# Relational graph convolution on one core: the 809-edge rows in transfers of 80 and 9 rows and seven iterations, sums ahead of adding up

### What does this kernel compute?

```
h = relu(layernorm(x))
out = h @ W_root + bias
for r in range(8):
    m = (edge_type == r)
    msg = h[src] @ W[r] * m[:, None]
    agg, cnt = segment_sum(msg, dst), segment_sum(m, dst)
    out = out + agg / maximum(cnt, 1)[:, None]
return x + out
```

### What does the change do?

The 89 full rows of 809 edges are loaded in two transfers, of 80 and of 9 rows, for each of dst, type and src. The conversion of the long parts' src to float moves from VectorE to ScalarE. LONG_B's steps go three to an iteration from iteration 8, over seven iterations, and what comes after them three iterations later. GpSimd's wait for the second half of LONG_B's words moves from its first group to its second, that for the first half stays. The row-by-row fetches start at block 14. In end() TensorE sums a group ahead of each adding up or relations that stood before it, and VectorE makes the last onehots and adds the last groups ahead of the finished blocks' sums.

```diff
--- before.py
+++ after.py
@@ -61,6 +61,8 @@
 GALL = TILES // GT
 VGROUPS = (ITERS - 1) * GROUPS + 2
 G0 = VGROUPS - GALL
+LONG_CUTS = (0, LONG_B.rows // 16 * 16, LONG_B.rows - 1)
+EDGE_LOADS = 3 + len(LONG_CUTS)
 LAST_ROW = E - LONG_B.first_edge - (LONG_B.rows - 1) * LONG_B.width
 LAG = 2
 ENDG = (ITERS - 1) * GROUPS - G0
@@ -78,7 +80,7 @@
 LOADS = 6
 FETCHED = (209 - G0, 264 - G0)
 FETCH = 16
-FETCH_FROM = 11
+FETCH_FROM = 14
 FETCH_TO = 46
 CH = BLOCKS // LOADS
 BLK_CUTS = (0, BLK // 16 * 16, BLK)
@@ -139,10 +141,12 @@
 PART_GROUPS = [0] + [v.first_group for v in LONGS]
 WORDS = [(0, 0), (1, 0), (2, 0), (2, 1)]
 PART_WORDS = [1, 2, 4]
-WORDS_IN = [None, 7, 12, 13]
-LOOPS_IN = [None, 7, 13]
+PART_OF_GROUP = {LONG_A.first_group: 2, LONG_B.first_group: 3, LONG_B.first_group + 1: 4}
+WORDS_IN = [None, 7, 15, 16]
+LOOPS_IN = [None, 7, 16]
 LONG_FROM = [3, 8]
-STATICS = 17
+LONG_PACE = [(0, 1, 2, 2, 0), (0, 1, 1, 1, 0)]
+STATICS = 20
 CHECKS = 4 * len(PART_GROUPS) + 6 + len(LONGS)
 WORDS_W = max([RC] + [v.rows * GT for v in LONGS])
 RAW_TILES = ceil(E / P)
@@ -454,9 +458,11 @@
                 sp.dma_start(first_i[WHOLE:RC, a, 0:w], rows_of(v, WHOLE * P, RC - WHOLE, w, RAW)).then_inc(done, 16)
                 w = LONG_A.width + more
                 sp.dma_start(long_i[0][:, a, 0:w], rows_of(v, LONG_A.first_edge, LONG_A.rows, w, LONG_A.width)).then_inc(done, 16)
-                w, rows = LONG_B.width + more, LONG_B.rows - 1
-                sp.dma_start(long_i[1][0:rows, a, 0:w], rows_of(v, LONG_B.first_edge, rows, w, LONG_B.width)).then_inc(done, 16)
-                sp.dma_start(long_i[1][rows:rows + 1, a, 0:LAST_ROW],
+                w = LONG_B.width + more
+                for p, e in zip(LONG_CUTS[:-1], LONG_CUTS[1:]):
+                    sp.dma_start(long_i[1][p:e, a, 0:w],
+                                 rows_of(v, LONG_B.first_edge + p * LONG_B.width, e - p, w, LONG_B.width)).then_inc(done, 16)
+                sp.dma_start(long_i[1][LONG_B.rows - 1:, a, 0:LAST_ROW],
                              rows_of(v, E - LAST_ROW, 1, LAST_ROW, LAST_ROW)).then_inc(done, 16)
 
 
@@ -603,8 +609,8 @@
                 if t % GT == 0:
                     if t == WHOLE:
                         pool.wait_ge(src_ready, 1)
-                    if g in PART_GROUPS[1:]:
-                        pool.wait_ge(src_ready, PART_WORDS[PART_GROUPS.index(g)])
+                    if g in PART_OF_GROUP:
+                        pool.wait_ge(src_ready, PART_OF_GROUP[g])
                     if user_before(g) >= 0 and g not in FETCHED:
                         pool.wait_ge(group_summed, user_before(g) + 1)
                 if g in FETCHED:
@@ -670,6 +676,9 @@
                                      (long[part - 1], long_i[part - 1], long_minus[part - 1], LONGS[part - 1].width))
                 nc.scalar.activation(to[:, 2, 0:w], of[:, 2, 0:w], ACT.Identity, bias=offset[:, 0:1],
                                      scale=float(KEYW)).then_inc(type_conv, 1)
+                if part:
+                    act.wait_ge(edges_in[0], 16 * EDGE_LOADS)
+                    nc.scalar.activation(to[:, 0, 0:w], of[:, 0, 0:w], ACT.Copy).then_inc(src_conv, 1)
 
             deviations(0)
             for k in range(NORM_STEPS):
@@ -678,7 +687,7 @@
                 else:
                     tile_deviations(0)
                 if k == NORM_STEPS - 1:
-                    act.wait_ge(edges_in[2], 80)
+                    act.wait_ge(edges_in[2], 16 * EDGE_LOADS)
                     typed_offsets(0)
                 act.wait_ge(norm_ready, k + 1)
                 for c in range(NORM_CUTS[k], NORM_CUTS[k + 1]):
@@ -1069,10 +1078,10 @@
 
                 def run_ends_of_long():
                     dve.wait_ge(type_conv, k + 2)
+                    dve.wait_ge(src_conv, k + 2)
                     checks_done()
                     prep_done()
                     counted(nc.vector.tensor_tensor(one, d, long[k][:, 1, 1:w + 1], ALU.subtract))
-                    counted(nc.vector.tensor_copy(srcs, word_i))
 
                 def keys_of_long():
                     counted(nc.vector.tensor_tensor(keys, d, keys, ALU.add))
@@ -1160,9 +1169,9 @@
             def long_work(i, q):
 
                 for k, since in enumerate(LONG_FROM):
-                    at = 5 * (i - since) + (0, 0, 1, 3, 5)[q]
-                    if since <= i and 1 <= q <= 3:
-                        for step in long_steps(k)[at:at + (0, 1, 2, 2, 0)[q]]:
+                    at = sum(LONG_PACE[k]) * (i - since) + sum(LONG_PACE[k][0:q])
+                    if since <= i:
+                        for step in long_steps(k)[at:at + LONG_PACE[k][q]]:
                             step()
 
             nc.vector.memset(top[:, :, :], 0.0).then_inc(eps_made, 1)
@@ -1170,7 +1179,7 @@
             for k in range(NORM_STEPS):
                 moments(k)
                 if k == 3:
-                    dve.wait_ge(edges_in[1], 80)
+                    dve.wait_ge(edges_in[1], 16 * EDGE_LOADS)
                     for to, of in zip([first, *long], [first_i, *long_i]):
                         nc.vector.tensor_copy(to[:, 1, :], of[:, 1, :]).then_inc(dst_conv, 1)
                 if k == 5:
@@ -1180,7 +1189,7 @@
                     first_ranks()
             tile_moments(0)
             scales(NORM_STEPS - 1)
-            dve.wait_ge(edges_in[0], 80)
+            dve.wait_ge(edges_in[0], 16 * EDGE_LOADS)
             nc.vector.tensor_scalar(first[:, 0, 0:RAW], first_i[:, 0, 0:RAW], -HOLE, None, ALU.add).then_inc(src_conv, 1)
             nc.vector.memset(ext[:, :], 0.0).then_inc(check_step, 1)
             check_steps[0] += 1
@@ -1641,19 +1650,19 @@
                 onehots(EARLY + 4, [])
                 add_group(EARLY + 2, at[4])
                 finish_sums(b2, EARLY + 3)
-                add_last_sum(b0)
+                onehots(ENDG, [])
                 make_last_block(b2)
-                onehots(ENDG, [])
+                onehots(ENDG + 1, [])
                 last_inverses(1, b2, 1)
                 dve.wait_ge(blk_made, 2 * b2 + 2)
                 add_group(EARLY + 3, at_last[0])
-                onehots(ENDG + 1, [])
+                add_last_sum(b0)
                 add_group(EARLY + 4, at_last[1])
+                add_group(ENDG, at_last[2])
+                make_last_block(b3)
                 add_last_sum(b1)
                 dve.wait_ge(bad_sum, 1)
                 nc.vector.tensor_scalar(flag[:, :], badT, 1.0, None, ALU.min).then_inc(flag_ready, 1)
-                add_group(ENDG, at_last[2])
-                make_last_block(b3)
                 dve.wait_ge(blk_made, 2 * b3 + 2)
                 add_group(ENDG + 1, at_last[3])
                 make_last_window(b3, *window)
@@ -1953,20 +1962,20 @@
                 last_relations(b0)
                 sums_of(EARLY + 2)
                 last_relations(b1)
+                sums_of(EARLY + 3)
                 add_up(b0)
-                sums_of(EARLY + 3)
                 tail_counts(1, b2, 1)
-                last_relations(b2)
                 pe.wait_ge(tail_inv_step, 2)
                 sums_of(EARLY + 4)
+                last_relations(b2)
+                pe.wait_ge(tail_inv_step, INV_STEPS + 2)
+                sums_of(ENDG)
                 add_up(b1)
                 pe.wait_ge(bad_ready, 1)
                 pe.wait_ge(group_added, EARLY + 3)
                 nc.tensor.matmul(badT, bad1[:, :], ones[:, 0:1], start=True, stop=True).then_inc(bad_sum, 1)
-                pe.wait_ge(tail_inv_step, INV_STEPS + 2)
-                sums_of(ENDG)
+                sums_of(ENDG + 1)
                 add_up(b2)
-                sums_of(ENDG + 1)
                 tail_counts(2, b3, 1)
                 last_relations(b3)
```

### What did one profiled run look like?

How to read it: one execution, slowest core, us unless ns; L and a number is a source line. 1 busy time by engine, 2 the same in 40 slices (tenths; PEclk the granted TensorE clock), 3 DMA queues, 4 the chain that set the end, 5 groups by cost and what they waited for, 6 DMA issues and landing times.

```text
span 1042.9 us, 17316 instructions
## 1 busy us (share of the span) xinstructions
PE 764.3 (73%) x4301; PEld 628.1 (60%) x4301; DVE 720.7 (69%) x2370; ACT 410.9 (39%) x811; POOL 754.9 (72%) x799
## 2 busy tenths in 40 slices
PE   0057787767878978788787787777878777787787
PEld 0037676656756756566566575665656666565676
DVE  2478898999688665765756657566575765746776
ACT  3587343432443424325234243342432425233242
POOL 7247777777777777777777777777777777777772
PEclk9998767576676766766767667676676867667679
DMA  4559222221222222222222222222222222222221
GB/s 123 188 157 219 74 56 56 53 53 51 58 56 59 56 57 57 57 59 58 56 58 56 59 57 56 60 54 59 58 56 59 57 57 58 57 58 57 57 57 28
DMA packets 52030, 70.97 MB, mean 68 GB/s; under 512 B 15346, under 2 KB 37037, under 8 KB 51931
## 3 DMA queue, kind: packets, MB, share of 16 engines
q0 software_dynamic: 25152, 51.56, 19.0%
q1 hardware_dynamic: 26779, 18.30, 6.7%
HBM read 63.40 MB, written 6.40 MB: 67 GB/s over the span
## 4 chain that ended last, share of the span: by engine, by line
POOL 53%; issue 19%; PE 9%; DVE 8%; DMA 5%; SPq 4%; ACT 2%; DVEq 0%; POOLq 0%
POOL hg L612 53%; PE acc L1809 3%; PE fin L1840 2%; DMA hg<-h_table,src_i 2%; DMA long_rows<-in_src 2%; DVE ring L1264 1%; SPq L459 1%; DVE onehot L1250 1%; SPq L468 1%; SPq L502 1%; DVE x_all L1348 1%; PE zp L1829 1%; ACT hg L717 1%; DMA x_all<-in_x 1%; DVE fin L1299 1%
## 5 line engine op out<-in xcount | busy, mean ns | idle before, releaser
L612 POOL DMA_INDIRECT hg<-h_table,src_i x762 | 729.8, 958 | 261.9 <-issue 228.3
L1809 PE MATMUL acc<-onehot,hg 128*128 128x96 f32 (+4 forms) x1584 | 410.0, 373 | 204.9 <-DMA hg<-h_table,src_i 154.3
L1809 PEld LDWEIGHTS acc<-onehot,hg 128*128 128x128 f32 x1584 | 321.6, 252 | 285.8 <-issue 220.9
L1264 DVE TENSOR_TENSOR ring<-ring,acc 128x512 f32 x264 | 179.9, 682 | 220.2 <-PE acc L1816 212.1
L742 ACT ACTIVATE hT<-zp 128x116 f32<-128x116 f32 x50 | 13.4, 267 | 526.1 <-PE zp L1847 524.6
L1250 DVE TENSOR_SCALAR onehot<-iota,key_f 128x96 f32<-128x96 f32 (+4 forms) x792 | 195.8, 292 | 10.1 <-issue 1.2
L1813 PE MATMUL acc<-onehot,ones_bf 128*128 128x96 bf16 (+4 forms) x792 | 202.4, 256 | 0.0
L1840 PE MATMUL fin<-w_sb,blk 128*116 128x128 f32 x800 | 170.6, 383 | 0.0
L1840 PEld LDWEIGHTS fin<-w_sb,blk 128*116 128x116 f32 x800 | 152.9, 275 | 12.0 <-issue 11.9
L1348 DVE SCALAR_TENSOR_TENSOR x_all<-fin,inv,x_all 116x128 f32<-116x128 f32 x400 | 138.9, 347 | 14.5 <-DVE x_all L1338 0.8
L732 ACT ACTIVATE loop_far<-iota,loop_key 96x256 f32<-96x256 f32 x264 | 132.4, 502 | 33.3 <-PE acc L1816 19.3
(11 more groups left out here) (191 smaller groups left out, 393.2 us busy)
## 6 DMA issues: line engine op xcount, KB each, us to landing
hg<-h_table SPq DMA_DIRECT2D x768, 0.5 KB
hg<-h_table,src_i POOLq DMA_INDIRECT x762, 2.5
out<-x_all SPq DMA_DIRECT2D x53, 58.0 KB
x_all<-in_x SPq DMA_DIRECT2D x7, 384.0 KB, 15.4
h_table<-h_all SPq DMA_DIRECT2D x7, 384.0 KB
h_all<-h_table SPq DMA_DIRECT2D x5, 504.0 KB
x_all<-in_x SPq DMA_DIRECT2D x5, 504.0 KB
w_sb<-in_L_gnn_W SPq DMA_DIRECT2D x1, 512.0 KB
```

Of the source, the lines that this page charges most:

```text
L612: nc.gpsimd.indirect_dma_start(out=hg[:, slot_of(t), :], out_offset=None, in_=x if g < XG else table, in_offset=bass.IndirectOffsetOnAxis( ...
L1264: nc.vector.tensor_tensor(ring[:, :, :, at], ring[:, :, :, at], acc[:, slot_of_group(g), :, :].rearrange("p a (r n) -> p a r n", r=R), ALU ...
L1809: nc.tensor.matmul(both[:, 0, :, a:e], hg[:, slot, :], hot.rearrange("p (r n) -> p r n", r=R), start=(j == 0), stop=(j == GT - 1), skip_gr ...
```

### How fast was the old version?

| what | us |
|---|---|
| median of 3 runs (1043.31 to 1045.2) | 1045.15 |
| the profiled execution's own time | 1044.91 |
| its span | 1042.9 |
| busy: PE, DVE, POOL | 764.3, 720.7, 754.9 |
| busy: ACT, PE weight loads | 410.9, 628.1 |
| share of the chain that ended last: POOL, issue, PE, DVE | 53%, 19%, 9%, 8% |

### What was predicted before the run?

GpSimd's row gathers, one every 1.263 us, were taken to bound the kernel. From 1044.9 us, 28.2 for the start, 0.4 for the packing and 1.1 for the end gave 1015.2, stated as 1015.3; range 1011 to 1022.

### What happened to the run time?

Change in run time: -2.7%.

The changed kernel took 1016.85 us (median of four runs, 1014.62 to 1018.74) beside 1045.18 for the kernel before: a ratio of 0.9732 [0.9707, 0.9757], 28 us less. Its profiled execution was the longest of the four, 1018.74 us with a span of 1016.8. Run again later, the same kernel took 1015.23 (0.9718 [0.9704, 0.9731]), with a profiled execution of 1014.77 and a span of 1012.7.

The account below looks back on a forecast made before the run.

Parts of the forecast that it names:

- The start: Up to the first gather from h_table: it comes at 35.2 us instead of 63.45, of which 28.2 us was counted.
- x at the rate of 244 GB/s: Loads at the start: 3.3 MB moved at 244 GB/s in 13.6 us once no transfer sits on one engine.
- Rival (a): The start gains less: first gather from h_table at 39 to 42 us, time 1019 to 1022; chance 0.13.
- the 6.2 us of landing: Between h's end and the first h_table gather: today's landing of the stores, expected to fall to 2.5 us.
- the clearing of ring columns ahead of the words: After h, ScalarE's 3.95 us of clearing delays the words; first onehot at 38.2 us, onehots move by only 25.9.
- The conversion on ScalarE: Copy of src between groups 0 and 1: about 1.5 us more on ScalarE, GpSimd waiting 0 to 1 us.
- the slack: At the start, group 1's sum ends 3.9 us before group 11 needs it; the forecast used all of it.
- The packing: Long rows over seven iterations: gather loss left as it is except 0.4 us won; bounds 4.8 won, 1 lost.
- the 1 us that I allowed: Lower bound of the packing over seven iterations: at most 1 us lost.
- The end: After the last gather: TensorE's and VectorE's new order starts b3's relations earlier, 1.1 us won.
- the bounds of 0 and 2.4: Limits on the end's gain: nothing if add_up(b2) still runs, 2.4 us if only the sums counted.
- rival (b): TensorE's clock: the end falls otherwise into the alternation of high and low clock, time 1019 us; chance 0.09.

Follow-up runs that it names:

- the probe: The changed kernel with 105 more VectorE operations whose results nobody reads (35 two-input additions, 35 reductions, 35 scalings): 1028.31 us, one run.

### Why was the prediction right?

**The start (-28.2; -28.8 in the first profile).** Each step came near its number: h done at 31.19 (31.5), from there to the gather 3.4 (3.7), first onehot 38.77 (38.2), group 11's sum 0.03 us late (0 to 1). The assumption that most could fail, x at the rate of 244 GB/s, held: 278 at 5 to 12 us. Rival (a) fell: the 6.2 us of landing went with the blocked engine. One mechanism was incomplete: whatever SP issued behind the long transfer had to wait for that engine's share of it, but of the 24.8 us by which VectorE had x later (39.77 against 14.95), 16.1 were that SP came to issue it later. Another was wrong, and its number right by luck. I had the clearing of ring columns ahead of the words; it ends at 35.04, and the words wait 0.78 us longer, for VectorE's chain of keys. The chain in order of time of the first profile goes through it:
```profile
29.74 0.31 ACT first_rows L677
30.14 0.30 DVE scratch L955
...
35.83 0.30 DVE top L996
```
The keys wait neither for src nor for the clearing but for ScalarE's scaling of the types, which stands behind nearly all of h in its queue.

**The conversion on ScalarE (inside the slack).** Right for the start, where TensorE's sum came 0.03 us late. That it also took 0.4 us off the gathers was wrong in sign in the profiles (185.1 us with the conversion on VectorE against 186.2), and too small for the times.

**The packing (-0.4; +2.0 and +1.8 in the 190 gathers of the two profiles).** From the first to the last gather the two are +3.3 and +1.2; the rest, +1.3 and -0.6, lies outside these 190, in the gathers ahead of them and in the last ones. This is the term that failed: "The same operations run, only further apart, so I leave that loss". The number of operations does not fix it. What each costs depends on where in it a gather starts, and a new pace, or one operation taken out from between two, sets these anew: 184.3 to 187.1 us for the same 190 gathers. The prediction counted the conversion as a saving, and with it gone from VectorE they took 1.1 us more; that this is such a shift is argued from the probe, not shown. The loss of 1.8 to 2.0 us in the changed kernel's lies beyond the 1 us that I allowed. That the words come in time was right, no gather waits for src_ready.

**The end (-1.1; -0.6 and -2.7).** The order alone gave 1.9, between the bounds of 0 and 2.4. b3's relations were forecast at 1034.2, 9.9 us after the last gather, and start 9.2 after it in the second profile and 11.3 in the first. I had add_up(b2) wait for nothing; it waits 0.64 for VectorE's sum of b1, which the new order puts behind b3's block. The clock gives 0.9 on top, which was not in the sum: rival (b) had it only as a loss. In the first profile it was a loss too: 1.2 GHz (0.50) for the nine microseconds from 17.7 us before the last gather, with TensorE busy in all of them, where the second profile's stretch at the same distance has 0.81. It comes 2.14 us late into the end (b2's relations at 1000.88 for a last gather at 998.74) and 0.07 in the second, which is the 2.1 us between 18.1 and 16.0. That the lower clock is the reason is inferred from the profiles at 0.50, 0.63, 0.64 and above, no run changes the clock alone; why it was lower in the one than in the other is open.

The errors of gathers and end have opposite signs; that is why 1015.2 lies within 0.4 us of the second profiled execution, and so near it is luck: the median of the first four runs is 1.6 us above it, the first profiled execution 3.5.

### What carries over to other kernels?

When the DMA engines stand at one sixteenth busy, or one issue takes 11 us, while an engine waits, look for a transfer with an awkward number of rows (89 here; 86 was half as bad): it delays not only itself but the landing of every transfer behind it, and it holds up the engine that issues them. Cutting off a few rows is nearly free. Beside gathers by GpSimd look at VectorE's kinds of operation and not at its busy share: additions of two inputs and long scalings held gathers, reductions did not. What one costs is a matter of phase, so a shift of order can be worth a couple of microseconds either way; fewer gathers were the one sure gain here, and fewer such operations are not tested. In a tail bound by TensorE, put real work into its gap: the order and the clock pay together, while filler gives back most of what it wins.

### What was unexpected of the hardware?

- SP needed 11.10 us to issue a transfer of one row behind one of 89, 5.33 for the two issues of 86 and 3 rows, and 0.74 for those of 80 and 9.
- An addition of two inputs that is running when a gather starts holds it until 0.80 to 0.83 us after its own end (25 of 25), a scaling likewise; one that begins after the gather does not lengthen it (29 of 29, down to 0.06 us after); a reduction of the same 0.99 us held none.
- Granted clock in the tail: from 1.00 to 0.57 behind 3 us with TensorE busy 1.73; 1.00 kept when that stretch is filled, by real work or by matmuls of no use.
- Nine microseconds of 1.2 GHz in one execution, and a mean of 0.81 in another of the same kernel, go with an end that differs by 2.1 us. The spans of the two differ by 4.1; the other 2.1, with rounding, lie in the gathers (964.1 and 962.0).
